# Late tiles of a routed feed-forward: centred output weights, pair sums on TensorE with diagonal weights, and stores issued ahead

## The edit

The weights `w2` come with the model dimension on the partitions, TensorE multiplies them by the centring matrix before the expert loop (16 products, in place of 30 small ones), and ACT copies them from PSUM; each expert row then has mean zero over its 128 values, so that no mean of the late sums has to be taken. SP stores the first 16 tiles ahead of its wait for the scatters. The last pairs are loaded in four transfers instead of eight, with both rows of a token side by side (1 KB a token). After its loop DVE writes 32 diagonal matrices with the pair weights over `w2`. TensorE passes its wait with 140 small products, begun when all but the last four scatters have been reached by POOL, and then sums each pair by two products with the diagonals into PSUM. ACT sums the squares from PSUM and takes the root, DVE inverts it and adds the scaled sum to `x` in one instruction for each tile. In the first 16 tiles only the names of the buffers change. The declarations of the semaphores are left out of the diff.

```diff
--- before.py
+++ after.py
@@ -76,7 +76,8 @@
 PARTS = tuple((k, k + ZT) for k in range(EARLY_TILES, NT, ZT))
 OUTS = tuple((k, k + ZT) for k in range(0, NT - ZT, ZT)) + ((NT - ZT, NT - 2), (NT - 2, NT))
 
-WAIT_START, WAIT_RED, WAIT_EXP, WAIT_ROWS = 90, 16, 16, 30
+WAIT_START, WAIT_RED, WAIT_EXP, WAIT_SUMS = 90, 16, 16, 140
+NEAR = 4
 BIG = 3.0e38
 
 assert STEP % 2 == 0 and EARLY_TILES <= RING and ZTURNS[0] > BTURNS[0] and ZTURNS[1] < TURNS - 1
@@ -261,9 +262,10 @@
         yl = fill[:].rearrange("p t w -> p (t w)")[:, 0:LT * D].rearrange("p (t d) -> p t d", d=D)
 
 
-        ya = sb("ya", [P, RING, D])
-        yb = sb("yb", [P, RING, D])
-        xt = [y_[:].rearrange("p t d -> p (t d)") for y_ in (ya, yb)]
+        yab = sb("yab", [P, RING, 2, D])
+        xt = [yab[:, i * RING // 2:(i + 1) * RING // 2, :, :].rearrange("p t i d -> p (t i d)") for i in range(2)]
+        w2t = w2[:].rearrange("p (e n) -> p e n", n=2 * F)[:, :, FC * D:2 * F]
+        diag = w2[:].rearrange("p (t i n) -> p t i n", i=2, n=P)
         za = w13[:].rearrange("p (t d) -> p t d", d=D)
         stz = sb("stz", [P, NT, 6])
         meanz = sb("meanz", [P, NT])
...
@@ -458,7 +467,7 @@
             sp.wait_ge(s_zero, 1)
             zeros(0)
             sp.dma_start(xt[1], xt_in[:, RING * P:NT * P]).then_inc(s_xt2[1], 16)
-            sp.dma_start(w2[:].rearrange("p (e n) -> p e n", n=2 * F)[:, :, 0:FC * D],
+            sp.dma_start(w2t,
                          w2_in.rearrange("p (e n) -> p e n", n=FC * D)).then_inc(s_we, 16)
             zeros(1)
             sp.wait_ge(s_fill, 1)
@@ -497,11 +506,9 @@
 
             def load_pairs(n):
 
-                first, end = PARTS[n]
-                rows = yo[(first - EARLY_TILES) * 2 * P:(end - EARLY_TILES) * 2 * P, :].rearrange(
-                    "(t p i) d -> i p t d", p=P, i=2)
-                for i, y_ in enumerate((ya, yb)):
-                    sp.dma_start(y_[:, first - EARLY_TILES:end - EARLY_TILES, :], rows[i]).then_inc(s_back2[n], 16)
+                first, end = (k - EARLY_TILES for k in PARTS[n])
+                rows = yo[first * 2 * P:end * 2 * P, :].rearrange("(t p i) d -> p t (i d)", p=P, i=2)
+                sp.dma_start(yab[:, first:end, :, :].rearrange("p t i d -> p t (i d)"), rows).then_inc(s_back2[n], 16)
 
             load(0, 0)
             load(0, 1)
@@ -514,11 +521,14 @@
                     load(turn + 1, 1)
                 if turn < LAST:
                     store(turn, 0)
+            early_outs = EARLY_TILES // ZT
+            for k in range(early_outs):
+                store_out(k)
             sp.wait_ge(s_yo, 16 * USED)
             sp.wait_ge(s_z, EARLY_TILES)
             for n in range(len(PARTS)):
                 load_pairs(n)
-            for k in range(len(OUTS)):
+            for k in range(early_outs, len(OUTS)):
                 store_out(k)
             sp.wait_ge(s_stored, 16 * len(OUTS))
 
@@ -614,9 +624,9 @@
 
                 at_least(pool, s_z, k - RING + 1)
                 at_least(pool, s_gat[k % ZT], 32 * (k // ZT))
-                for i, y_ in enumerate((ya, yb)):
+                for i in range(2):
                     pool.indirect_dma_start(
-                        out=y_[:, k % RING, :], out_offset=None, in_=yg[r],
+                        out=yab[:, k % RING, i, :], out_offset=None, in_=yg[r],
                         in_offset=bass.IndirectOffsetOnAxis(ap=slots[:, i, k:k + 1], axis=0),
                     ).then_inc(s_gat[k % ZT], 16)
 
@@ -630,6 +640,8 @@
             pool.wait_ge(s_rows, 1)
             for j in range(USED):
                 pool.wait_ge(s_ye, LAST * STEP + j + 1)
+                if j == USED - NEAR:
+                    pool.sem_inc(s_near, 1)
                 pool.indirect_dma_start(
                     out=yo, out_offset=bass.IndirectOffsetOnAxis(ap=out_rows[:, j:j + 1], axis=0),
                     in_=yl[:, j, :], in_offset=None).then_inc(s_yo, 16)
@@ -717,6 +729,13 @@
 
                 act.wait_ge(s_rwp, 1)
                 nc.scalar.activation(rwc[:], route_[:, 0:E], ACT.Copy).then_inc(s_rwc, 1)
+
+            def output_weights():
+
+                for n in range(4):
+                    act.wait_ge(s_w2p, n + 1)
+                    at = w2[:].rearrange("p (e n) -> p e n", n=2 * F)[:, 2 * n:2 * n + 2, 0:FC * D]
+                    nc.scalar.activation(at, pb[4 + n].rearrange("p (e n) -> p e n", e=2), ACT.Copy).then_inc(s_w2c, 1)
 
             tables = itertools.count(1)
 
@@ -773,6 +792,7 @@
                     squares2(f, 1)
                     deviations2(f)
                     deviations3(g)
+                    output_weights()
                     norm3(g, 0, TG)
             high(0, 0)
             high(1, 1)
@@ -835,12 +855,17 @@
                     nc.scalar.activation(zn[:, k, :], za[:, k, :], ACT.Identity, bias=shift[:, k:k + 1],
                                          scale=rz[:, k:k + 1]).then_inc(s_zn, 1)
 
-            def late_first_rows(n):
-
-                act.wait_ge(s_back2[n], 32)
-                for k in range(*PARTS[n]):
-                    nc.scalar.activation(za[:, k, :], ya[:, k - EARLY_TILES, :], ACT.Copy,
-                                         scale=wt1[:, k:k + 1]).then_inc(s_zal, 1)
+            def late_squares(n):
+
+                act.wait_ge(s_zsum, n + 1)
+                for i, k in enumerate(range(*PARTS[n])):
+                    nc.scalar.activation(zn[:, k, :], pb[n][:, i * P:(i + 1) * P], ACT.Square,
+                                         accum_out=varz[:, k:k + 1]).then_inc(s_sqlate, 1)
+
+            def late_deviations(n):
+                part = slice(*PARTS[n])
+                act.wait_ge(s_sqlate, PARTS[n][1] - EARLY_TILES)
+                nc.scalar.activation(sdz[:, part], varz[:, part], ACT.Sqrt, bias=eps[:], scale=1.0 / D).then_inc(s_sdlate, 1)
 
             def out_deviations(i, first, end):
                 act.wait_ge(s_sumz, i + 1)
@@ -850,14 +875,9 @@
             out_deviations(0, 0, EARLY_TILES)
             act.wait_ge(s_shift, 1)
             norm_out(0, EARLY_TILES)
-            act.wait_ge(s_wt, 6)
-            late_first_rows(0)
-            for i, (first, end) in enumerate(PARTS):
-                if i + 1 < len(PARTS):
-                    late_first_rows(i + 1)
-                out_deviations(i + 1, first, end)
-                act.wait_ge(s_shift, i + 2)
-                norm_out(first, end)
+            for n in range(len(PARTS)):
+                late_squares(n)
+                late_deviations(n)
 
         @block.vector
         def _(dve):
@@ -1230,22 +1250,36 @@
 
             def first_row(k, which):
                 dve.wait_ge(s_gat[which], (k >> 2) * 32 + 32)
-                V.tensor_scalar(row(za, k), row(ya, wrap(k)), wt1[:, bass.ds(k, 1)], None, ALU.mult).then_inc(s_za, 1)
+                V.tensor_scalar(row(za, k), pair_row(0, k), wt1[:, bass.ds(k, 1)], None, ALU.mult).then_inc(s_za, 1)
 
             def second_row(k):
-                if isinstance(k, int) and k >= EARLY_TILES:
-                    dve.wait_ge(s_zal, k - EARLY_TILES + 1)
-                else:
-                    dve.wait_ge(s_za, k + 1)
-                V.scalar_tensor_tensor(row(za, k), row(yb, wrap(k)), wt2[:, bass.ds(k, 1)], row(za, k),
+                dve.wait_ge(s_za, k + 1)
+                V.scalar_tensor_tensor(row(za, k), pair_row(1, k), wt2[:, bass.ds(k, 1)], row(za, k),
                                        ALU.mult, ALU.add).then_inc(s_z, 1)
 
             def sum_moments(k):
                 hold(s_z, k + 1)
                 V.bn_stats(row(stz, k), row(za, k)).then_inc(s_stz, 1)
 
-            def wrap(k):
-                return k & (RING - 1)
+            def pair_row(i, k):
+                return yab[:, bass.ds(k & (RING - 1), 1), i, :].rearrange("p a d -> p (a d)")
+
+            def diagonals(k):
+
+                for i, wt in enumerate((wt1, wt2)):
+                    V.tensor_scalar(diag[:, k - EARLY_TILES, i, :], ident, wt[:, k:k + 1], None, ALU.mult).then_inc(s_diag, 1)
+
+            def late_inverted(n):
+                part = slice(*PARTS[n])
+                dve.wait_ge(s_sdlate, n + 1)
+                V.reciprocal(rz[:, part], sdz[:, part]).then_inc(s_rzlate, 1)
+                dve.wait_ge(s_rzlate, n + 1)
+
+            def late_added(n):
+
+                for i, k in enumerate(range(*PARTS[n])):
+                    V.scalar_tensor_tensor(x[:, k, :], pb[n][:, i * P:(i + 1) * P], rz[:, k:k + 1], x[:, k, :],
+                                           ALU.mult, ALU.add).then_inc(s_out, 1)
 
 
             def variances(n, first, end):
@@ -1270,16 +1304,6 @@
 
                 dve.wait_ge(s_zn, k + 1)
                 V.tensor_tensor(x[:, k, :], zn[:, k, :], x[:, k, :], ALU.add).then_inc(s_out, 1)
-
-            def sums_of(tiles_):
-
-
-                n = len(tiles_)
-                for i in range(n + 1):
-                    if i < n:
-                        second_row(tiles_[i])
```

(59 more changed lines are left out.)

## The computation

```python
def ffn(inputs, router_w, w1, w3, w2):            # E = 8 experts, K = 2, F = 256, H = 128
    x = inputs.reshape(-1, h)
    logits = x @ router_w
    top_vals, top_idx = jax.lax.top_k(logits, K)
    importance = jax.nn.softmax(top_vals, axis=-1)
    combine = jnp.sum(jnp.where(one_hot, importance[..., None], 0.0), axis=1)
    gate = jax.nn.silu(jnp.einsum('th,ehf->etf', x, w1))
    up = jnp.einsum('th,ehf->etf', x, w3)
    expert_out = jnp.einsum('etf,efh->eth', gate * up, w2)
    return jnp.einsum('te,eth->th', combine, expert_out)

x = x + layernorm(attention(layernorm(x)))
x = x + layernorm(ffn(layernorm(x)))              # layernorm: (x - mean) / sqrt(var + 1e-5)
```

## Baseline

| | |
|---|---|
| median of 3 runs | 268.1 us (267.69 to 270.45) |
| profiled execution | 268.14 us, of which the profile's span is 266.3 us |
| mean granted TensorE clock | 0.859 of full speed |

### Profiler output for the unedited kernel

The page is one execution under the profiler, slowest core; times in us unless marked ns, Lnnn a source line. Parts: engine busy times, 40 slices in busy tenths (PEclk is TensorE's granted clock), DMA queues, the critical chain, the costliest instruction groups (busy, mean ns, idle before and its releaser), DMA issues.

```text
span 266.3 us, 5484 instructions
## 1 busy us (share of the span) xinstructions
PE 206.6 (78%) x1394; PEld 178.0 (67%) x1395; DVE 164.6 (62%) x651; ACT 169.3 (64%) x568; POOL 166.9 (63%) x189
## 2 busy tenths in 40 slices
PE   8489989989983988999999999999999996000000
PEld 8477967968872766888888889898898985000000
DVE  3858569996668795444444456777677442511784
ACT  2255632944946856777777777777777778911673
POOL 8999149677777317777777770277777777770000
PEclk9979867858779599999999999999999999655555
DMA  7999990011321204454544475333433311115922
GB/s 236 418 314 396 393 431 16 25 59 49 101 78 60 69 1 131 129 133 145 171 145 140 138 73 151 89 90 99 122 92 90 98 51 49 50 59 150 329 83 79
DMA packets 42823, 36.84 MB, mean 138 GB/s; under 512 B 8388, under 2 KB 39108, under 8 KB 42295
## 3 DMA queue, kind: packets, MB, share of 16 engines
q1 hardware_dynamic: 38480, 27.76, 33.7%
q0 software_dynamic: 4320, 8.89, 10.5%
q10 hardware_dynamic: 6, 0.01, 0.0%
HBM read 18.81 MB, written 17.83 MB: 138 GB/s over the span
## 4 chain that ended last, share of the span: by engine, by line
PE 64%; DVE 12%; POOL 8%; ACT 7%; issue 4%; DMA 3%; SPq 1%; POOLq 0%; ACTq 0%
PE pair L1557 15%; PE pair L1485 8%; PE pair L1486 8%; PE pair L1487 8%; PE pair L1549 7%; POOL yo L633 4%; PE pair L1464 3%; PE pair L1399 3%; PE pair L1454 3%; PE pair L1367 2%; DMA yb<-yo 2%; DVE x L982 2%; PE pair L1355 1%; ACT squares L659 1%; ACT xn L675 1%
## 5 line engine op out<-in xcount | busy, mean ns | idle before, releaser
L592 POOL DMA_INDIRECT xg<-xn,slots x64 | 61.8, 966 | 30.2 <-issue 18.3
L1557 PEld LDWEIGHTS pair<-w,hidt 128*128 128x128 f32 x348 | 50.5, 190 | 11.7 <-issue 5.7
L1557 PE MATMUL pair<-w,hidt 128*128 x348 | 54.6, 279 | 0.0
L1043 DVE TENSOR_TENSOR hid<-pair,gate 128x256 f32<-128x256 f32 x87 | 36.8, 423 | 18.9 <-ACT gate L714 18.1
L1485 PE MATMUL pair<-w13h,xh 128*128 x87 | 42.6, 490 | 5.8 <-DVE xl L1038 5.7
L714 ACT ACTIVATE gate<-pair 128x256 f32<-128x256 f32 x87 | 33.3, 383 | 21.4 <-PE pair L1487 21.2
L1038 DVE TENSOR_TENSOR xl<-pair,xh 128x128 fp32r<-128x128 f32 x87 | 25.3, 291 | 32.3 <-ACT xh L710 32.1
L633 POOL DMA_INDIRECT yo<-fill,out_rows x39 | 37.5, 961 | 11.9 <-issue 9.8
L1486 PE MATMUL pair<-w13l,xh 128*128 x87 | 35.2, 405 | 0.0
L1487 PE MATMUL pair<-w13h,xl 128*128 x87 | 35.0, 403 | 0.0
L1549 PE MATMUL pair<-front,hid 128*128 128x128 f32 x174 | 33.7, 275 | 1.3 <-DVE hid L1043 1.3
(11 more groups left out here) (179 smaller groups left out, 386.6 us busy)
## 6 DMA issues: line engine op xcount, KB each, us to landing
xe<-xg SPq DMA_DIRECT2D x22, 256.0 KB, 2.8
xg<-zero SPq DMA_DIRECT2D x6, 512.0 KB, 9.3
yg<-ye SPq DMA_DIRECT2D x12, 256.0 KB, 2.5
xg<-fill SPq DMA_DIRECT2D x1, 2600.0 KB, 15.6
x<-in_query SPq DMA_DIRECT2D x4, 512.0 KB, 10.9
w<-in_w SPq DMA_DIRECT2D x1, 2048.0 KB, 13.2
out_x<-x SPq DMA_DIRECT2D x7, 256.0 KB, 3.9
ya<-in_query_t SPq DMA_DIRECT2D x1, 1024.0 KB, 12.7
```

The source lines that it names most:

```text
L592: pool.indirect_dma_start(out=xg[r], out_offset=bass.IndirectOffsetOnAxis(ap=slots[:, i, k:k + 1], axis=0), in_=xn2[:, k, 0:W if r == NB - ...
L1043: V.tensor_tensor(hid[:, k % 2, :], pb[2 + k % 2][:, F:2 * F], gate[:, k % 2, :], ALU.mult).then_inc(s_h, 1)
L1557: ins = T.matmul(pb[6 + k % 2][:, 0:D], hidt[:, k % 2, c * P:(c + 1) * P], w2[:, bass.ds(col + c * D, D)], start=(c == 0), stop=(c == FC - 1))
```

## Timing with the edit

Run time went down by 2.7%.

The changed kernel took 261.41 us (median of 4 runs, 260.85 to 262.11) against 268.23 us; the ratio is 0.9733, with a 95% interval of 0.9687 to 0.9779. The prediction was 261.1 us. The profiled execution took 261.45 us, with a span of 259.4 us.

The account below looks back on a forecast made before the run. The prediction took the tail to wait for POOL's scatters, then the last 16 tiles' loads, sums and stores. Saving 8.4 us there, less a loop start 1.2 to 1.5 us later, nets 7.0: 268.1 to 261.1 us, range 258.6 to 265.0.

Parts of the forecast that it names:

- The path up to the scatters: Up to the last scatter's landing: way stays, 241.44 us before; only the loop and scatters start 1.2 to 1.5 us later.
- The loads: Tail, after the last scatter: first 512 KB can land near 244.4 us, other parts every 1.6 us at 327 GB/s.
- The filler: TensorE ahead of the late sums: 140 small products from near 235.4 to 245.5 us, raising the clock from 0.50.
- the clock's part of the mechanism: TensorE's late sums: 7.1 us for 16 tiles at full clock, 14.2 us if the clock stays at 0.50.
- Behind the last sum: Tail's end: squares 1.15 us, root and reciprocal 0.8, adds 1.2, from 252.6 to 255.7; 257.9 with the store.
- The tail's gain in sum: From the last scatter's landing through the last stores: 8.4 us saved, span end at 257.9 us instead of 266.3.
- The price of centring the weights ahead of the expert loop: Before the expert loop: 16 products delay ACT's normalisation 2.8 us, shrunk by 1.64; loop and scatters start 1.2 to 1.5 later.

## Looking back

### Why the total came out right, and which steps missed

The main cause of the gain is the new arithmetic of the last 16 tiles: two products with diagonal weights on TensorE, squares from PSUM on ACT, one scaled add on DVE, no mean. With this part put back to its old form, and TensorE's filler gone with it, the kernel took 268.83 us against 268.71 us of the kernel before, ratio 0.9994, and the tail, the stretch from the last scatter's landing to the end of the last add, took 21.94 us instead of 15.79 (22.66 before). In the old form four tiles follow each other at 4.02 us, of which DVE is busy for 3.55: it adds the second rows, takes mean and variance and adds to `x`. In the new form it has 1.30 us of work for four tiles, and they follow at 1.79 us, TensorE's pace at full clock. With the new arithmetic but no filler the tail took 17.00 us, so the filler made at most 1.2 us of the gain. No run separates what the sums on TensorE, the mean left out and the merged scaling and adding gave each.

Step by step:

- The path up to the scatters. The forecast left it as it was, apart from the loop's start. It became 0.51 us longer between the loop's last copy and the last landing (17.33 to 17.84 us), which was missed. Most scatters took 0.98 to 1.08 us instead of 0.96 while DVE wrote the 32 diagonal matrices, some stayed at 0.96, and one or two of 1.00 to 1.08 us also came ahead of the diagonals. With the diagonals the stretch was 17.84 to 17.90 us in six traces, one of them without the early stores and one without the filler; without diagonals and filler and with the early stores it was 17.50. So most of it goes with the diagonals. The Trainium skill, SBUF — State Buffer, section Who interferes with whom, says that a DVE `tensor_scalar` can enter a mode that takes the port pair shared with GpSimd, and that whichever of the two came first keeps it while the other waits. The traces agree in direction, by 0.02 to 0.12 us on single scatters.
- The loads. The first part was put at 3.0 us behind the last scatter's landing; the sums began at 3.88 us. This was sized from a scatter's 2.23 us and was 0.9 us short, but it cost the forecast nothing: by its sum the sums began only when the filler had ended, 4.1 us behind the landing. The loads' form did not matter: with eight transfers of 512 byte pieces in place of four of 1 KB pieces the tail took 15.72 us.
- The filler. This step failed. The forecast had 140 small products begin near 235.4 us, when POOL came to the 36th of its 39 scatters, and lift the clock from 0.50. They began at 222.97 us, 12.0 us before that scatter ran, because POOL's program had set its mark when the tile's result was there, while nine scatters ahead of it still waited to be carried out. The filler ended at 230.95, TensorE idled for 14.2 us, and its clock stood at 0.50 (1.2 GHz) again when the sums began: 9.04 us instead of the 7.1 forecast. With the filler moved to DVE's eighth diagonal, about where the forecast had it, the sums ran at full clock from the start, in 7.2 us, and the tail was 14.72 us, 1.07 us shorter and close to the 14.3 of the forecast. So the clock's part of the mechanism held, and the mark's moment was wrong. The Trainium skill, Advanced Engine Details and Errata, section Sequencer Loop, says that a sequencer pushes engine instructions into a queue and goes on reading while control instructions are executed. If the mark is such a control instruction it runs ahead of the queued scatters, and the trace agrees, by these 12.0 us.
- Behind the last sum the forecast had 3.1 us to the last add and 2.2 us of storing; measured 2.87 and 2.3.
- The tail's gain in sum was put at 8.4 us and was 6.87 us. The slow first sums cost 1.94 us of it; the start of the sums and the work behind them came 0.2 us better each.
- The price of centring the weights ahead of the expert loop. The forecast took 1.4 us off the gain and let it stay. The delay came (1.31 us, from ACT's first square behind the attention of the last group to the loop's first product), but 1.03 us of it were won back inside the loop: TensorE had worked longer ahead of the loop, and the granted clock in 86.6 to 92 us was 0.68 instead of 0.50. With the weights not centred both stretches were as before (8.94 and 137.28 us, against 8.91 and 137.39). Their sum was 146.22 and 146.30 us in the two traces without the centring and 146.27 to 146.59 in the six with it, a net price between nothing and 0.4 us. The step missed by taking a delay ahead of a phase for a delay of its end.
- 0.94 us of the profiled execution's gain lies ahead of the stages that the change touches and differs between executions: ACT's first square began at 76.87 us, and at 78.60 to 79.54 in six more kernels that do the same up to there.

So it was luck that the forecast of 261.1 us stood 0.3 us from the measured 261.41. Its errors balanced: 1.5 us too much in the tail and 0.5 us of unforeseen slower scatters, against 1.1 us too high a price at the front and 0.9 us that came from nowhere in the change. The kernel with eight loads, as long as the changed one from that first square to the last add (180.0 against 180.2 us), took 262.92 us in its one execution.

Open: how long the first sums run at 1.2 GHz. It was 3.3 to 4.1 us in three traces with the early filler and the early stores, 6.1 us in one with the stores put back and 6.0 us in one without the filler. One trace of each cannot tell an effect of the edit from a difference between executions.

### What to carry to other kernels

Where groups of tiles follow each other at the pace of one engine's own work, taking work off that engine, here on to an idle TensorE, is worth more than faster transfers that feed it; compare the engine's busy time with the length of one group, and put only the arithmetic back to see which of the two paid. A mark that an engine sets beside its queued transfers says where its program is, not where the transfers are: let a filler wait for a thing that is done near the moment wanted, and look in the timeline whether it ends just before the work that needs the clock. A delay ahead of a phase is to be followed to the phase's end before it is subtracted.

### What the runs showed of the hardware that was not expected

- POOL's mark between its 35th and 36th indirect transfer had been seen by TensorE 12.0 us before the 36th ran (222.97 against 234.93 us).
- Most of POOL's indirect transfers of 0.96 us became 0.98 to 1.08 us beside DVE's 32 `tensor_scalar` of 128x128 f32, and the last landing came 0.3 to 0.4 us later (17.84 to 17.90 us behind the loop's last copy in six traces, against 17.50 in the one without the diagonals).
- Sixteen f32 products in place of 30 small bf16 ones, ahead of an idle time of 4.1 us instead of 4.7, kept TensorE's clock full for the first products behind it: 1.00 at the loop's first product in six traces, 0.50 in the two with the small products. In the six the loop was 0.5 to 1.3 us shorter than in the two.
